# Routing one image and projecting the next in one stage of an eight-image vision kernel

**Profile.** How to read it: one execution, slowest core, us unless ns; L and a number is a source line. 1 busy time by engine, 2 the same in 40 slices (tenths; PEclk the granted TensorE clock), 3 DMA queues, 4 the chain that set the end, 5 groups by cost and what they waited for, 6 DMA issues and landing times. The chain is left out here.

```text
span 10497.8 us, 120765 instructions
## 1 busy us (share of the span) xinstructions
PE 7909.4 (75%) x43454; PEld 3752.0 (36%) x43454; DVE 7048.8 (67%) x12966; ACT 4514.8 (43%) x7182; POOL 2412.9 (23%) x1315
## 2 busy tenths in 40 slices
PE   5778777697777967788776977779677777869674
PEld 2352324323253233522243232532335232532353
DVE  6866687675966768666876759667686658767313
ACT  3433544344443634335443444436343354434321
POOL 3500053101620035000531015200350005310242
PEclk9986899788997989868997889979898789978897
DMA  2010000100001000100001000010001000010025
GB/s 84 1 46 1 12 17 1 46 1 19 9 11 36 1 28 0 46 1 12 17 1 46 1 16 9 9 38 1 22 0 46 1 11 10 1 46 1 24 59 177
DMA packets 144417, 239.28 MB, mean 23 GB/s; under 512 B 38339, under 2 KB 109806, under 8 KB 137296
## 3 DMA queue, kind: packets, MB, share of 16 engines
q1 hardware_dynamic: 108752, 198.01, 6.6%
q0 software_dynamic: 16512, 24.07, 0.8%
q10 hardware_dynamic: 18560, 9.44, 0.3%
HBM read 135.42 MB, written 122.68 MB: 25 GB/s over the span
## 5 line engine op out<-in xcount | busy, mean ns | idle before, releaser
L1679 DVE TENSOR_REDUCE l_attention_mx<-bank 128x1 f32<-128x512 f32 (+3 forms) x2880 | 1763.8, 658 | 664.1 <-PE bank L1533 357.1
L1631 ACT ACTIVATE l_attention_pr<-bank 128x1024 f32<-128x1024 f32 (+3 forms) x1856 | 1414.6, 798 | 1099.1 <-PE bank L1555 607.0
L682 POOL TENSOR_TENSOR l_scan_hc<-l_scan_state,l_scan_cbc 128x960 f32<-128x960 f32 (+1 forms) x640 | 1367.8, 2137 | 1232.5 <-DVE l_scan_state L669 1232.4
L1533 PE MATMUL bank<-l_attention_K,l_attention_Q 48*128 48x512 f16 (+3 forms) x3200 | 1113.2, 416 | 64.9 <-DVE l_attention_mx L1679 50.8
L614 PE MATMUL bank<-l_scan_hc,cf 128*128 128x480 f32 (+1 forms) x2560 | 1139.6, 565 | 13.1 <-POOL l_scan_hc L682 13.1
L669 DVE TENSOR_TENSOR_SCAN l_scan_state<-bank,l_scan_end,l_scan_u 128x480 f32<-128x480 f32 (+1 forms) x1024 | 1133.9, 1148 | 0.0
L1551 PE MATMUL bank<-l_attention_Q,l_attention_K 51*128 51x512 f16 (+3 forms) x3712 | 829.5, 356 | 50.1 <-DMA l_attention_Q<-l_attention_rows 35.6
L1566 PE MATMUL bank<-l_attention_pr,l_attention_V 128*32 128x512 f32 (+3 forms) x7424 | 862.8, 541 | 0.0
L653 DVE TENSOR_TENSOR l_scan_u<-xc,bank 128x960 f32<-128x960 f32 (+1 forms) x640 | 696.6, 1088 | 204.1 <-PE bank L596 204.1
L920 PEld LDWEIGHTS bank<-l_attention_V,l_attention_pr 128*128 128x128 f32 x5184 | 688.3, 193 | 53.6 <-ACT l_attention_pr L958 3.2
L490 POOL MEMSET gpad<- 128x2500 f32 x8 | 17.4, 2181 | 2995.4 <-POOLq L125 2995.4
(11 more groups left out here) (347 smaller groups left out, 12551.1 us busy)
## 6 DMA issues: line engine op xcount, KB each, us to landing
dram_parts<-l_attention_hl SPq DMA_DIRECT2D x64, 576.0 KB, 10.9
l_attention_Q<-dram_parts SPq DMA_DIRECT2D x48, 576.0 KB, 7.6
l_attention_K<-dram_parts SPq DMA_DIRECT2D x48, 576.0 KB, 8.2
dram_y<-dram_zero SPq DMA_DIRECT2D x16, 1152.0 KB, 7.5
l_combine_y<-dram_y SPq DMA_DIRECT2D x8, 2304.0 KB, 16.6
dram_buf<-A SPq DMA_DIRECT2D x10, 1188.0 KB, 14.0
l_expert_xe<-dram_buf SPq DMA_DIRECT2D x48, 247.5 KB, 3.2
X<-in_x SPq DMA_DIRECT2D x16, 576.0 KB, 7.9
```

The costliest lines, as they stand in the source:

```text
L682: nc.gpsimd.tensor_tensor(hc[:, s % (LAG + 1), :, 0:w], state[:, s % LONG, :, 0:w], mid(cbc[:, s % RING, 0:w], NH2), ALU.mult).then_inc(z. ...
L1533: ins = nc.tensor.matmul(bank[:, b, a * n * P:(a + 1) * n * P], Q[at:at + ROWS, r, j * P:(j + 1) * P], K[at:at + ROWS, r, m0 * P:(m0 + n) ...
L1631: nc.scalar.activation(pr[:, at:at + 2, c0:c0 + w], bank[:, 2 * (e % 2):2 * (e % 2) + 2, c0:c0 + w], ACT.Exp).then_inc(z.p_rdy, 1)
L1679: nc.vector.tensor_reduce(mx[:, units[u][0], h0:h0 + 2 * nh - 1:2, j, m0 // GN], bank[:, first_bank((what, x)), 0:nh * n * P].rearrange("p ...
```

**Timings so far.**

| what | before |
| --- | --- |
| median of 3 runs | 10505.45 us (10495.43 to 10509.81) |
| the profiled execution | 10499.56 us, span 10497.8 us |
| mean granted TensorE clock | 0.86 of full speed |
| busy share: PE, DVE, ACT, POOL | 75%, 67%, 43%, 23% |
| load of x, one of two halves | 576 KB, 7.9 us from issue to landing |
| first boundary: issue of the load of x | 1295.10 us |
| first boundary: last gate matmul ends, last normalized token tile written | 1276.76 us, about 1271 us |
| first boundary: sends on GpSimd | 1303.23 to 1357.97 us |
| first boundary: the scan's first matrix work on VectorE | 1408.06 us |

**Computes.**

```python
x = x + _L0_conv_ref(_gn(x), ...)        # project, depthwise 3x3 conv, state-space scan, norm, gate, project
x = _L1_conv_ref(x, Wb, Wc, Wd, gamma)   # full attention
t = _to_tokens(x)
t = t + _L2_attn_ref(_ln_t(t), ...)      # attention in windows
t = t + _L2_ffn_ref(_ln_t(t))
t = t + _L3_attn_ref(_ln_t(t), ...)      # causal attention
t = t + _L3_ffn_ref(_ln_t(t), ...)       # top 2 of 8 experts
...
def _L3_ffn_ref(x, gate_w, w1, b1, w2, b2):
    probs = jax.nn.softmax(xf @ gate_w.T, axis=-1)
    topk_vals, topk_idx = jax.lax.top_k(probs, K)
    pos = jnp.cumsum(onehot, axis=0)[jnp.arange(N * K), flat_e] - 1
    keep = pos < C
    ...
```

**Patch.** The programs of l0_project and of l3_route become functions that write them for each engine, and the loop's last stage runs both: routing of image b, and projection of image b + 1. The first projection stands ahead of the loop; the last image stands behind it, with a routing stage that also sends. The sends of an image now run in the stage that routes it, after its routing, not in the next image's projection. The load of x waits for the store of t and for the normalized tokens, since it overwrites k.X. VectorE's part of routing is cut in two, choose and place, with the group norm of the next image between them. The count that was in bank 5 goes to bank 7. One arena of SBUF holds the tiles that live through an image's first block, and the tiles of the three attentions.

```diff
+def l3_route_and_project(nc, A, k, b, m):
+    with ExitStack() as ctx, stage(nc, PROJECT + " " + ROUTE + " sent marked") as (block, z):
+        p = project_programs(nc, A, k, m, z, tiles(nc, ctx, "l0_project_"))
+        r = route_programs(nc, A, k, b, z, tiles(nc, ctx, "l3_route_"))
+        @block.sync
+        def _(sp):
+            r.put(sp)
+            sp.wait_ge(z.r_saved, 16)
+            sp.wait_ge(z.r_a_rdy, len(GROUPS))
+            p.load(sp, b + 1)
+            r.gates(sp)
+        @block.tensor
+        def _(pe):
+            r.transposes(pe)
+            p.transposes(pe)
+            r.counts(pe)
+            p.matmuls(pe, counted=z.r_based)
+        @block.scalar
+        def _(act):
+            nc.scalar.preload_act_table_set(LN_EXP)
+            r.activations(act)
+            p.copies(act)
+            p.activations(act)
+        @block.gpsimd
+        def _(pool):
+            p.clear(pool)
+            pool.wait_ge(z.r_a_rdy, len(GROUPS))
+            pool.wait_ge(z.r_routed, 1)
+            send_rows(nc, pool, A, k, z.sent, z.marked)
+        @block.vector
+        def _(dve):
+            link = linker(dve, z.r_link)
+            r.choose(dve, link)
+            p.groups(dve)
+            r.place(dve, link)
+            p.main(dve)
...
+def project_programs(nc, A, k, m, z, t):
...
+    def load(sp, b):
...
+    def groups(dve):
...
+    def main(dve):
...
+                pe.wait_ge(z.xp_sb, q + 1)
+                if counted is not None and q == 0:
+                    pe.wait_ge(counted, 1)
...
+def route_programs(nc, A, k, b, z, t):
...
+    def choose(dve, link):
...
+    def place(dve, link):
...
+class Arena:
+    def __init__(self, nc, ctx, words):
+        self.nc, self.words, self.at = nc, words, 0
+        self.memory = tiles(nc, ctx)("work", [P, words])
...
+    def tiles(self, ctx, prefix=""):
+        self.at = 0
+        own = tiles(self.nc, ctx, prefix)
+        def tile(name, shape, dt=F32):
+            ap = self.take(shape, dt)
+            return own(name, shape, dt) if ap is None else ap
+        return tile
...
@@ l1_attention, l2_attention, l3_attention
-        t = tiles(nc, ctx, "l1_attention_")
+        t = k.arena.tiles(ctx, "l1_attention_")
...
@@ program
-        with nc.Fori(0, images) as b:
-            with ExitStack() as l0:
...
-                l0_project(nc, A, k, b, m)
...
-            l3_route(nc, A, k, b)
-        send_last(nc, A, k)
+        with ExitStack() as work:
+            k.arena = Arena(nc, work, 3 * NH2 * T + 2512 + T)
+            m = l0_tiles(k)
+            l0_project(nc, A, k, 0, m)
+            with nc.Fori(0, images - 1) as b:
+                image(nc, A, k, b, m)
+                l3_route_and_project(nc, A, k, b, m)
+            image(nc, A, k, images - 1, m)
+            l3_route(nc, A, k, images - 1)
```

More of the change, by code:

```diff
@@ L9 @@
 from contextlib import ExitStack, contextmanager
+from itertools import count
 from math import gcd
@@ L104, in constants @@
     return f, g
+SERIAL = count()
 class Kept:
@@ L128, in tiles, with take @@
 def tiles(nc, ctx, prefix=""):
-    return lambda name, shape, dt=F32: ctx.enter_context(nc.sbuf_tensor(prefix + name, shape, dt))
+    return lambda name, shape, dt=F32: ctx.enter_context(nc.sbuf_tensor(f"{prefix}{name}_{next(SERIAL)}", shape, dt))
+class Arena:
+    def __init__(self, nc, ctx, words):
+        self.nc, self.words, self.at = nc, words, 0
+        self.memory = tiles(nc, ctx)("work", [P, words])
+    def take(self, shape, dt):
+        n, size = 1, 2 if dt in (BF16, F16) else 4
+        for d in shape[1:]:
+            n *= d
+        words = -(-n * size // 64) * 16
+        if self.at + words > self.words:
+            return None
+        ap = self.memory[0:shape[0], self.at:self.at + words]
+        self.at += words
+        ap = (ap if dt == F32 else ap.bitcast(dt))[:, 0:n]
+        names = "abcd"[:len(shape) - 1]
+        return ap if len(shape) == 2 else ap.rearrange("p (" + " ".join(names) + ") -> p " + " ".join(names), **dict(zip(names, shape[1:])))
+    def tiles(self, ctx, prefix=""):
[5 more added lines that the diff above has]
+        return tile
 def linker(engine, sem):
@@ L352, in copy_groups @@
             nc.scalar.activation(d, s, ACT.Identity, bias=bias, scale=scale).then_inc(sb, 1)
-def l0_project(nc, A, k, b, m):
[L363 to L377, removed]
+PROJECT = ("x_in tr_ps tr_sb link gn_ps ve lnv rstd g main_ps main_sb xp_ps xp_sb dt_ps "
+           "dt_abs a_link dt_ln relu dt_rdy dtn_ps split clear conv c_link db_link db_rdy")
@@ new lines, with transposes, matmuls, ring @@
+ROUTE = ("r_link r_ve r_lnv r_rstd r_a_rdy r_tr_ps r_tr_sb r_lg_ps "
+         "r_exp_in r_exp_out r_m_rdy r_cnt r_routed r_based r_saved")
+Project = namedtuple("Project", "load transposes matmuls copies activations clear groups main")
+Route = namedtuple("Route", "put gates transposes counts activations choose place")
+def project_programs(nc, A, k, m, z, t):
+    bank = k.bank
+    RING = 3
+    xT = t("xT", [P, T])
+    st, mv, sm = t("gn_st", [P, len(GROUPS), 6]), t("gn_mv", [P, 2]), t("gn_sm", [P, 8])
+    xp = t("xp", [SPLIT_ROWS, RING, CH])
+    bc = t("bc", [DS, RING, 2, CH])
+    hpad = t("hpad", [P, SIDE + 2, SIDE + 2])
+    res = t("res", [SPLIT_ROWS, 2, CH])
+    ab, rl = t("ab", [P, NH2, CH]), t("rl", [P, NH2, CH])
+    span = [(r * SIDE, n * SIDE) for r, n in CHUNKS]
+    NC = len(CHUNKS)
+    def load(sp, b):
+        x = A["x"][bass.ds(b, 1)].rearrange("a (j p) c -> p (a j) c", p=P)
+        for p in range(0, P, P // 2):
+            sp.dma_start(k.X[p:p + P // 2], x[p:p + P // 2]).then_inc(z.x_in, 16)
+    def transposes(pe):
+        pe.wait_ge(z.x_in, 32)
+        transpose_tiles(nc, pe, k, k.X, z.tr_ps, z.tr_sb)
+    def matmuls(pe, counted=None):
+        pe.wait_ge(z.link, 2)
+        nc.tensor.matmul(bank[:, 4, 0:1], k.cst("gn"), mv[:, 0:1], start=True, stop=True).then_inc(z.gn_ps, 1)
+        pe.wait_ge(z.link, 5)
+        nc.tensor.matmul(bank[:, 5, 0:1], k.cst("gn"), sm[:, 2:3], start=True, stop=True).then_inc(z.gn_ps, 1)
+        pe.wait_ge(z.g, 1)
+        def ring(j):
+            if j >= 4:
+                pe.wait_ge(z.main_sb, j - 3)
+        def grid(c, dy, dx):
+            r, n = CHUNKS[c]
+            return m.gpad[:, r + dy:r + dy + n, dx:dx + SIDE]
+        for c in range(NC):
+            ring(c)
+            nc.tensor.matmul(bank[:, c % 4, 0:span[c][1]], k.w_h1[:], grid(c, 1, 1), start=True, stop=True).then_inc(z.main_ps, 1)
+        for c in range(NC + 2):
+            if c < NC:
+                n, j = span[c][1], NC + c
+                ring(j)
+                for tap in range(9):
+                    ins = nc.tensor.matmul(bank[:, j % 4, 0:n], k.w_tap[:, tap, :], grid(c, tap // 3, tap % 3),
+                                           start=tap == 0, stop=tap == 8)
+                ins.then_inc(z.main_ps, 1)
+            if 1 <= c <= NC:
+                q, (t0, n) = c - 1, span[c - 1]
+                pe.wait_ge(z.main_sb, NC + q + 1)
+                pe.wait_ge(z.conv, q + 1)
+                if q:
+                    pe.wait_ge(z.xp_sb, q)
+                for h in range(NH2):
+                    ins = nc.tensor.matmul(bank[0:SPLIT_ROWS, 4, 0:n], k.w_xp[:, h, :], m.xc[:, h, t0:t0 + n],
+                                           start=h == 0, stop=h == NH2 - 1)
+                ins.then_inc(z.xp_ps, 1)
+                pe.wait_ge(z.xp_sb, q + 1)
+                if counted is not None and q == 0:
+                    pe.wait_ge(counted, 1)
+                if q:
+                    pe.wait_ge(z.relu, q)
+                for h in range(NH2):
+                    ins = nc.tensor.matmul(bank[:, 5 + h, 0:n], k.w_dt[:, h * P:(h + 1) * P], xp[:, q % RING, 0:n],
+                                           start=True, stop=True)
+                ins.then_inc(z.dt_ps, 1)
+            if c >= 2:
+                q, (t0, n) = c - 2, span[c - 2]
+                pe.wait_ge(z.dt_rdy, q + 1)
+                if q:
+                    pe.wait_ge(z.db_rdy, q)
+                for h in range(NH2):
+                    ins = nc.tensor.matmul(bank[0:DS, 7, 0:n], k.w_dtn[:, h, :], m.dt[:, h, t0:t0 + n],
+                                           start=h == 0, stop=h == NH2 - 1)
+                ins.then_inc(z.dtn_ps, 1)
+        for c in range(NC):
+            for h in range(NH2):
+                j = 2 * NC + NH2 * c + h
+                ring(j)
+                nc.tensor.matmul(bank[:, j % 4, 0:span[c][1]], k.w_z[:, h * P:(h + 1) * P], grid(c, 1, 1),
+                                 start=True, stop=True).then_inc(z.main_ps, 1)
+    def copies(act):
+        copy_groups(nc, act, k, xT, z.tr_ps, z.tr_sb)
+    def activations(act):
+        norm_root(nc, act, k, sm[:, 4:5], sm[:, 6:7], sm[:, 5:6], z.ve, z.lnv, z.rstd)
+        link = linker(act, z.a_link)
+        act.wait_ge(z.clear, 2)
+        for c, (r, n) in enumerate(CHUNKS):
+            act.wait_ge(z.main_ps, c + 1)
```

(148 more changed lines are left out.)

246 lines of the change are left out of this document (85 added, 161 removed).

**Outcome.** The kernel needs nearly the same time, 0.42% less.

The changed kernel takes 10455.97 us (median of 11 runs, 10439.42 to 10481.53); the kernel before takes 10495.43 us in the runs beside it (median of 11). The ratio is 0.9958, with a 95% interval of 0.9947 to 0.9969: faster by 44 us (33 to 56), somewhat over a third of the 117 us that were forecast. The time lies above the range given, 10,350 to 10,430 us.

The account below looks back on a forecast made before the run. VectorE's chain at image boundaries was taken as the bound: 18.5 us less, minus 2 us for a longer TensorE wait, 16.5 at seven boundaries (115 us), plus about 3 at the end, gave 10,388 us, between 10,350 and 10,430.

Parts of the forecast that it names:

- the sum itself: At image boundaries: 16.5 us saved at each of seven, 115 us, plus about 3 us at the end, giving 10,388 us.
- The arena moves addresses, not work: Tiles of the first block and attentions: their new addresses were claimed to leave the work unchanged; no cost was counted.
- The overlap itself: Between routing and projection: early x, transposes behind choosing, group norm before placing; convolution at 1300.6 instead of 1319.15, 18.5 us less.
- The allowance for a longer wait: At TensorE's second dt product: 2 us taken off per boundary for waiting some 7 us for the first softplus, not 1.7.
- The danger named: In projection: TensorE's clock stays low after the longer wait, 21 us lost per boundary, about 10,655 us; slower 0.03.
- The 3 us at the end: Behind the last image: about 3 us saved because the last sends need no stage of their own.
- The sends stayed hidden: On GpSimd in the merged stage: 55 us of sends, begun at 1301, end near 1356, before the stage at about 1389.

**Why the predicted gain was too large.**

The step that failed is the sum itself. It took 16.5 us at each of seven passages (from the end of one image's third attention to the start of the next image's scan) and 3 us at the end, and forecast 10,388 us. It put at nothing the loop's jump back at its new place, GpSimd's clears beside routing's normalization, and the new addresses. The kernel came to 10,456 us, and in its trace a passage gained 10.2 us.

- **The main cause is the loop's jump back.** The change moved the top of the loop from ahead of the projection to ahead of the scan. Before, the jump lay just ahead of the fetch of x, for which TensorE sat idle 21.02 us, and writing that loop out changed the time by no more than can be measured (ratio 0.9991, 0.9978 to 1.0003). Now nothing covers it: TensorE idles 5.31 us at the scan's start and 3.15 us at its third step, and the profile shows nothing that it waits for. Writing the loop out took 62 us (19 either way) off the changed kernel; 39 us of that stand in its trace at the jump, 25.0 in the passages and 13.8 in the scans. In a kernel with the arena and both stages apart, moving the top of the loop alone cost 23 us (16 either way) and brought the same two idle times, 5.08 and 3.52 us.
- **The clears were overlooked.** Before, GpSimd's three memsets ran while VectorE had nothing to do. Merged, they ran beside routing's normalization, and a refinement of 18 values took 2.44 us instead of 0.18, up to the end of the third memset. In six of seven passages the gate's product, which scores the experts, then ran at the lower clock and took 7.69 us. With the memsets moved behind the normalization the kernel was 23 us faster (18 either way), and the seven passages were 28.7 us shorter in the trace.
- **"The arena moves addresses, not work" was wrong about the cost.** The arena alone made the kernel before 22 us slower (ratio 1.0021, 1.0012 to 1.0029). 22.5 us of trace lie in the second attention and the stretch behind it. 14.2 of them come behind the attention's maxima, where TensorE waits 0.3 us longer for a transfer and its granted clock then falls to 0.65 for some microseconds. How the addresses do this is open.
- **The overlap itself was right.** Fetching x early, choosing while the transposes run, and putting the group norm ahead of the placing gave about what was forecast. With the loop written out and the clears moved a passage took 129.9 us, against 148.1 before and 146.9 before with the loop written out. Between the two written-out loops that is 17.0 us less, where 16.5 were forecast.
- **The allowance for a longer wait was too large.** 2 us were taken off, because TensorE's second dt product would come after a longer wait for VectorE and so run slowly. But it ran slowly before as well: it took 3.54 us instead of 3.08, and the product behind it 2.78 instead of 2.20, 1.0 us more together at the first boundary. The idle time ahead of it grew by 3.3 us there (3.02 to 6.36), not by the 5 forecast. The danger named, that the clock stays low for the rest of the projection, did not come: the taps behind took 7.51 us, as before.
- **The 3 us at the end did not come.** Counted from the end of the last third attention, the last send ended after 84.8 us, and after 84.1 before. The last image's gate product took 7.69 us there instead of 4.57; with the loop written out it took 4.73, and the last send ended after 81.7.
- **The sends stayed hidden**, as forecast: they ended near 1355 us, and the stage's last ScalarE work ended at 1387.

The price of the clears could have been read in the trace of the kernel before. In the second attention of each of its eight images a refinement of 18 values took 9.49 us, up to the end of a memset on GpSimd. No kernel here removes that one (timelines, first image):

```profile
638.33 15.45 POOL L1218 MEMSET l_attention_K<- 3x18432 f16 x1 [154.67 <-POOLq L125]
```

```profile
644.32 9.49 DVE L320 TENSOR_SCALAR l_attention_tmp<-l_attention_tmp 128x18 f32<-128x18 f32 x1
```

The parts do not sum to the last microsecond: the third attention varies from image to image with the granted clock (355.6 to 362.9 us before, 343.2 at a mean clock of 0.89 to 362.2 at 0.82 after), and no run here ties that to an edit.

The Trainium skill, page "Runtime: NRT & Kernel Launch", section "Instruction fetch mechanics", says that a taken branch to a target outside the fetched window stalls until that page has been brought in, while straight code is fetched ahead. The traces agree in what they show: idle time without a releaser behind the jump, 5.31 and 3.15 us, none of it in the written-out loop; and in the 14 us around that place the two instruction queues moved 10 packets with the jump and 1 without. That late packets are what TensorE waits for, no row here shows.

The Trainium skill, page "SBUF — State Buffer", section "Who interferes with whom", says that a tensor_scalar of VectorE in a two-port mode and a GpSimd instruction exclude each other for a whole instruction, while a VectorE instruction with two SBUF inputs is held up only by a GpSimd instruction that reads. The trace agrees: beside the same memset the refinement's tensor_tensor and scalar_tensor_tensor took 0.18 us each, and its tensor_scalar 2.44. In which mode the tensor_scalar ran, no row here shows.

**What to carry to other kernels.**

When a loop is turned so that another stage stands at its top, look at what covered the jump before and what covers it now: a jump ahead of a fetch cost nothing measurable, and one ahead of a busy stage cost about 6.5 us each time (39 us in the trace over six jumps). When two stages are merged, go through the engine that had been idle as well: its housekeeping now runs beside work that it can hold up, and the trace of before may show what such a meeting costs. Time a change of memory layout by itself, even when it moves no work.

**What the runs showed of the hardware.**

- A refinement of 18 values on VectorE, one tensor_scalar of 0.18 us, took 2.44 and 9.49 us beside memsets on GpSimd, each time up to the memset's end. The tensor_tensor beside the same memset kept its 0.18 us.
- With the early clears TensorE was idle 11.26 us ahead of routing's transposes at seven boundaries. At six of them the gate's product behind the transposes took 7.69 us at a granted clock of 0.50, at one 4.80 us at 0.83. After 9.0 us of idle time it took 4.6 to 4.7 us at all seven boundaries with late clears, and 7.69 us in the last image of the changed kernel. The idle time by itself does not tell which.
- With the arena alone a wait of 1.85 to 1.89 us amid busy matmuls was followed by a fall of the clock in all eight images (0.65 over 4.9 us in one of them). In the changed kernel two waits of 1.85 and 2.15 us were not, and after 1.56 us in the kernel before the clock stayed at 1.00.
- The jump's idle time came in two parts, 5.31 us at once and 3.15 us about 3 us of work later. With the loop written out the first place had 1.32 us, released by the barrier, and neither place had idle time without a releaser.
